# Causal mask of an attention: added by TensorE in PSUM, or selected by Pool on the probabilities

## The diff under test

TensorE adds the mask: after each score matmul of a step in `DIAG`, a second matmul accumulates `maskb` (through the identity) on the 128 columns of the diagonal block. Pool's selection and its semaphore are gone, and the sums wait for the exponentials in every step.

```diff
-        a_mask = Steps(sem("masked"), [f"{2 * s + p}" for s in DIAG for p in range(2)])
...
                         ins = pe.matmul(st[:, hh, off:BANK], ka[0:AUG + PARTS, q, hh, P * j:P * (j + 1)],
-                                        qa[0:AUG + PARTS, q, hh, BANK * c + off:BANK * (c + 1)], start=True, stop=True)
+                                        qa[0:AUG + PARTS, q, hh, BANK * c + off:BANK * (c + 1)], start=True, stop=s not in DIAG)
+                        if s in DIAG:
+                            ins = pe.matmul(st[:, hh, off:off + P], maskb[:], identb[:], start=False, stop=True)
                     ins.then_inc(a_st.sem, 1)
...
-                    if s in DIAG:
-                        pe.wait_ge(a_mask.sem, a_mask.by(str(2 * s + 1), u))
-                    else:
-                        pe.wait_ge(a_exp.sem, a_exp.by(str(2 * s + 1), u))
+                    pe.wait_ge(a_exp.sem, a_exp.by(str(2 * s + 1), u))
...
-            for steps in (f_pool, a_mask, row_of_ready):
+            for steps in (f_pool, row_of_ready):
...
                 for s in range(NS):
-                    c, j = STEPS[s]
-                    if s in DIAG:
-                        off = P * j - BANK * c
-                        for p in range(2):
-                            n = 2 * s + p
-                            alone(pool, a_exp.sem, a_exp.by(str(n), u), waited_pool)
-                            at = prob[:, n % 4, :, off:off + P]
-
-                            nc.gpsimd.affine_select(out=at, in_=at, compare_op=ALU.is_ge, fill=0.0, base=0,
-                                                    pattern=[[0, 2], [1, P]], channel_multiplier=-1).then_inc(a_mask.sem, 1)
-                    elif ahead and s == PLAIN[0]:
+                    if ahead and s == PLAIN[0]:
                         gather(b + 2, range(4 * q, 4 * q + 4))
```

## What the kernel has to compute

```python
scores = jnp.einsum('bhqd,bhkd->bhqk', q, k) * scale
causal = jnp.tril(jnp.ones((t, t), dtype=bool))
scores = jnp.where(causal[None, None], scores, -jnp.inf)
att = jax.nn.softmax(scores, axis=-1)
y = jnp.einsum('bhqk,bhkd->bhqd', att, v)
```

## Baseline

| | before |
|---|---|
| median of 3 executions | 2439.24 us (2433.74 to 2440.17) |
| profiled execution | 2435.16 us, span 2433.4 us |
| mean granted TensorE clock | 0.949 |
| TensorE matmul busy | 2151.2 us (88%) |
| VectorE busy | 1444.9 us (59%) |
| ScalarE busy | 980.0 us (40%) |
| Pool busy | 631.7 us (26%) |

### Profiler output for the unedited kernel

How to read it: one execution, slowest core, us unless ns; L and a number is a source line. 1 busy time by engine, 2 the same in 40 slices (tenths; PEclk the granted TensorE clock), 3 DMA queues, 4 the chain that set the end, 5 groups by cost and what they waited for, 6 DMA issues and landing times. The chain is left out here.

```text
span 2433.4 us, 33253 instructions
## 1 busy us (share of the span) xinstructions
PE 2151.2 (88%) x12485; PEld 1294.9 (53%) x12485; DVE 1444.9 (59%) x3137; ACT 980.0 (40%) x1437; POOL 631.7 (26%) x943
## 2 busy tenths in 40 slices
PE   5699999999999999999999999769959999999890
PEld 4334453453453453453453443448747777777680
DVE  3577768768768768768768774272212333332464
ACT  1316636636636636636636556421112222222110
POOL 2103213113113113113112112126750000000677
PEclk9769999999999999999999999879989999999995
DMA  3615414514514514514514522147562333232687
GB/s 107 132 29 119 107 56 98 145 48 102 145 55 95 145 57 93 145 57 93 145 57 89 128 56 80 59 139 228 197 216 98 129 108 119 98 108 87 213 260 210
DMA packets 185373, 283.10 MB, mean 116 GB/s; under 512 B 22940, under 2 KB 152604, under 8 KB 178972
## 3 DMA queue, kind: packets, MB, share of 16 engines
q1 hardware_dynamic: 170876, 245.30, 36.4%
q0 software_dynamic: 14336, 35.67, 4.9%
HBM read 145.79 MB, written 135.00 MB: 115 GB/s over the span
## 5 line engine op out<-in xcount | busy, mean ns | idle before, releaser
L1007 DVE TENSOR_REDUCE mx<-sm 128x1 f32<-128x512 f32 (+3 forms) x1536 | 763.5, 548 | 136.3 <-PE sm L600 128.9
L817 ACT ACTIVATE prob<-st 128x1024 f32<-128x1024 f32 (+3 forms) x768 | 581.4, 811 | 345.7 <-PE st L645 345.4
L597 PE MATMUL sm<-ka,qa 96*128 96x512 bf16 (+3 forms) x1536 | 483.8, 344 | 34.8 <-DMA ka<-qk_parts 16.5
L894 POOL TENSOR_SCALAR_AFFINE_SELECT prob<-prob 128x256 f32<-128x256 f32 x512 | 208.0, 413 | 788.4 <-ACT prob L817 784.1
L645 PE MATMUL st<-qa,ka 99*128 99x512 bf16 (+3 forms) x1536 | 373.8, 332 | 31.7 <-ACT prob L817 14.0
L597 PEld LDWEIGHTS sm<-ka,qa 96*128 96x128 bf16 x1536 | 146.0, 99 | 405.0 <-DVE mx L1007 302.0
L660 PE MATMUL pv<-prob,v 128*32 128x512 f32 (+3 forms) x3072 | 329.5, 501 | 1.4 <-POOL prob L894 1.0
L600 PE MATMUL sm<-maskb,identb 128*128 128x128 bf16 x1024 | 233.2, 229 | 0.0
L645 PEld LDWEIGHTS st<-qa,ka 99*128 99x128 bf16 x1536 | 128.5, 99 | 140.9 <-issue 38.0
L570 PE MATMUL st<-big,w_qk 128*128 128x512 f32 x384 | 166.7, 594 | 7.0 <-DVE big L974 7.0
L1658 DVE TENSOR_TENSOR e_in<-e_sil,gu 128x512 f32<-128x512 f32 x80 | 55.0, 687 | 192.4 <-ACT e_sil L1604 190.4
(11 more groups left out here) (190 smaller groups left out, 2751.0 us busy)
## 6 DMA issues: line engine op xcount, KB each, us to landing
qk_parts<-parts SPq DMA_DIRECT2D x64, 384.0 KB, 3.3
ka<-qk_parts SPq DMA_DIRECT2D x192, 128.0 KB, 7.7
queues<-zero SPq DMA_DIRECT2D x32, 640.0 KB, 3.6
xg<-queues SPq DMA_DIRECT2D x40, 512.0 KB, 4.2
expert_out<-eo SPq DMA_DIRECT2D x40, 512.0 KB, 2.9
qa<-qk_parts SPq DMA_DIRECT2D x32, 384.0 KB, 6.0
h_rows<-hx SPq DMA_DIRECT2D x8, 1024.0 KB, 4.6
qa<-qk_parts SPq DMA_DIRECT2D x32, 256.0 KB, 6.4
```

Source lines behind the costliest of these rows:

```text
L597: ins = pe.matmul(sm[:, max_bank(k), 0:w], qa[0:AUG, slot, hh, P * i:P * (i + 1)], ka[0:AUG, slot, hh, k0:k0 + w], start=True, stop=not diag)
L817: a(prob[:, n % 4, :, off:BANK], st[:, 2 * p:2 * p + 2, off:BANK], ACT.Exp).then_inc(a_exp.sem, 1)
L894: nc.gpsimd.affine_select(out=at, in_=at, compare_op=ALU.is_ge, fill=0.0, base=0, pattern=[[0, 2], [1, P]], channel_multiplier=-1).then_in ...
L1007: nc.vector.tensor_reduce(mx[:, hh, kk:kk + 1], sm[:, max_bank(k), 0:w], AX.X, ALU.max, negate=True).then_inc(m_dve.sem, 1)
```

## Timing with the edit

Slower: a run takes 1.5% more time than it did.

The changed kernel took 2473.03 us (median, 2470.8 to 2476.78), the kernel before 2439.51 us in the same comparison: a ratio of 1.0146 with a 95% interval of 1.0126 to 1.0167, so 33.5 us (31 to 41 by the interval) slower. The profiled execution after took 2471.04 us, with a span of 2469.2 us and a mean granted clock of 0.949, as before.

A forecast was written before the change was run, and what follows sets the result against it. The prediction took TensorE, closely followed by VectorE, to bound the attention stage. To about 2438 us it added 36 us for the matmuls, less about a microsecond for Pool's removed selection, and forecast 2475 us, range 2455 to 2495 us.

The forecast's parts named there:

- The price of one matmul: On TensorE: each of 1024 added 128x128 matmuls costs 0.06 us, the distance between starts; 61 us if all on the path.
- Which steps hide it: Of a unit's eight diagonal steps, three absorb the added matmuls in TensorE's waits, leaving 5/8 of 61 us paid.
- The other two paid steps: Steps 0 and 2 of a unit, among the five of eight diagonal steps paid at 0.06 us per added matmul.
- What the removal gives back: Pool's 512 selections, 208 us of work, are hardly on the path; removing them is worth about a microsecond.
- The last two units: Of 32 units, these have no maxima beside them and wait for the exponentials; added matmuls free there, a factor 30/32.
- the 36 of the sum: Cost of the added matmuls on TensorE in the attention stage: 61 x 5/8 x 30/32 = 36 us.
- The strongest way to the other side: VectorE limits most diagonal steps, TensorE's waits hide the added matmuls; time stays about 2438 us; chance within 0.3% 0.07.

## Review

### Why the prediction was right

The prediction was 2475 us, and the changed kernel took 2473.0, against 2439.5 before. The main cause of the 33.5 us is that TensorE executes 1024 more matmuls of 128x128 in a stage in which several of its steps have no slack, at 0.06 us each where nothing hides them. With these matmuls taken out again and no mask in their place the kernel took 2433.1 us. Against the kernel before as it ran beside it (2438.05 us), that is 5.0 us less: the removal of Pool's selection gave back 5.0 us, and the matmuls cost 33.5 + 5.0 = 38.5.

The steps of a unit are numbered 0 to 11; 0 to 3 and 8 to 11 are those on the diagonal, and each gets four masks, which is 0.24 us at 0.06 us each. A sequence has four units, and each of the 32 units runs these steps; in all but the last two, TensorE also computes blocks of maxima for a later unit, which VectorE reduces.

- **The price of one matmul.** It was read from the distance of the starts of successive narrow matmuls, 0.06 us, and not from their busy time of 229 ns. Right: in the steps 8, 9 and 10 of a unit the step grew by 0.24 us, in the changed kernel and also with the masks put into these three steps alone (384 matmuls, 2452.6 us, 14.6 more than before). With 360 matmuls of the same shape added to the blocks of maxima of these steps, and not to the scores, they grew by 0.22 us and the kernel took 2453.6 us. So it is the engine's time that costs, whichever result the matmul belongs to. The Trainium skill, page "TensorE: Matmul & The Clock Gate", section "Back-to-back issue gap", gives 56 ns as the gap of such a matmul in isolation and 81 ns for a sustained stream with weight loads; this trace, at 0.06 us, agrees with the former, although every matmul here has a weight load of its own.
- **Which steps hide it.** The prediction took steps 1, 3 and 11, behind which TensorE waited for VectorE's reductions, as absorbed and the other five as paid. Right in substance: steps 3, 11 and 1 (the last in second and fourth units alone; in the others it lies in one interval with step 0) added 2.2 us together, where the full price would have been 18 us (30 units x 2.5 steps x 0.24); steps 8 to 10 added 21.6 us, and 30 x 3 x 0.24 is 21.6. In step 1 the waits of 0.27 and 0.37 us for VectorE are where the masks went. With only the 640 masks outside steps 8 to 10 on TensorE the kernel was 10.9 us slower, and with the other 384 alone 14.6 us: the price depends on the step, not on the number.
- **The other two paid steps met their sum by luck.** Step 2 was charged 7.2 us and cost 4.9. Step 0 was charged 3.6 us in the second and fourth units of the sequences and cost 1.3: TensorE waits there for ScalarE's exponentials, 0.86 us before the change and 0.70 after it in 13 of these 15 units. The starts of the first units were charged 1.7 us and cost 1.9. The starts of the third units (steps 0 and 1) were charged 1.7 us and cost 5.3. Where the granted clock of such a start was nearly the same before and after, its eight masks cost 0.45 us (at 0.89) and 0.8 us (at 0.75); differences of 1.6 and 1.7 us stand where it was lower after, and of the clock the prediction says nothing. Together these were charged 14.2 us and cost 13.4.
- **What the removal gives back.** The prediction had about 1 us, from TensorE's waits for Pool (the row of 3072 products that it reads this from holds those of the four steps off the diagonal too, which changes nothing in the 1 us). This is the term that was mis-sized: with the selection gone and no mask in its place the kernel took 5.0 us less than before (2433.1 against 2438.05), and a selection that masks nothing took as long as the kernel before. Waits of one engine show only what it waited for directly. Pool also held up a VectorE operation on the way to the next unit's maxima, 353 ns beside the selection and 280 ns without. The Trainium skill, page "SBUF — State Buffer", section "SBUF: two separate sides", has VectorE and GpSimd exclude each other on a pair of ports where a VectorE operation has two inputs in SBUF and the GpSimd operation reads SBUF; the trace agrees, since the neighbouring operation with one input in PSUM took 279 ns in both. In the trace, 1.8 of the 5 us lie in the intervals behind that operation and 1.6 us in the last two units; where the rest lies stays open.
- **The last two units**, without maxima, were taken as free, and they were: apart from the start of the last sequence's third unit they were 0.4 us shorter than before. That start took 2.6 us more, with a mean granted clock of 0.66 in place of 0.79.
- **The total.** The matmuls cost 2.5 us more than the 36 of the sum, and the removal gave back 4 us more than the one microsecond that it had. These pull in opposite directions, so that the total came out 2 us off. The two profiled executions give 38.6 us in the attention and 36 us in their spans against 33.5 us in the medians; the one before, 2435.2 us, lies 4 us below its median.
- **The strongest way to the other side**, that VectorE limits most of the diagonal steps and hides everything, fell: VectorE's wait for TensorE grew by just the added 0.24 us in a late step, from 0.55 to 0.79 us. VectorE limits only about three of the eight.

### What to carry to other kernels

Before work is moved from an engine with time to spare to one that sets the pace, price it step by step: for each step see which engine waits for which, and charge the distance between successive starts of the same instruction wherever the receiving engine doesn't wait. A selection of 413 ns on an engine with time to spare was cheaper here than two matmuls of 0.06 us on the busy one. The waits for the relieved engine can show too little of what its relief gives back: here, taking the work alone away showed five times as much.

### What the runs showed that was not expected

From the second sequence on, the third unit starts behind the matmuls of the expert layer's gate, which write only 8 columns each, and there the granted clock is at its lower level of 1.2 GHz for a while. The gate's matmuls in the kernel before, then windows of the kernel before and after in the fourth sequence (busy us and instructions of PE, PEld, DVE, ACT and POOL, then the granted clock, the DMA share and GB/s):

```profile
800.91 3.63 PE L738 MATMUL st<-w_gate,yT 128*128 128x8 f32 x32
```

```profile
805.10:809.00 3.90, 3.83 (x17) 2.11 (x18) 2.01 (x5) 2.09 (x3) 0.81 (x2) 0.56 1.07 339
809.00:815.00 6.00, 5.96 (x57) 2.55 (x54) 5.53 (x17) 3.19 (x6) 2.44 (x6) 1.00 1.06 183
```

```profile
819.70:825.40 5.70, 5.65 (x27) 3.29 (x28) 2.97 (x8) 2.86 (x3) 0.00 (x0) 0.50 1.09 284
825.40:831.00 5.60, 5.60 (x61) 2.82 (x60) 4.43 (x13) 2.57 (x5) 0.00 (x0) 1.00 1.03 168
```

There an added mask costs 0.10 us, as the timeline after shows:

```profile
820.13 0.31 PE L647 MATMUL st<-identb,maskb 128*128 128x128 bf16 x1
820.23 0.63 PE L644 MATMUL st<-qa,ka 99*128 99x512 bf16 x1
```

How long the clock stays down differs from sequence to sequence in both kernels, and the length of the start follows it. The intervals from the last sums of the second unit to the first sums of the third, with their mean granted clock:

| sequence | before, us (clock) | after, us (clock) | difference, us |
|---|---|---|---|
| 2 | 16.06 (0.82) | 15.62 (0.89) | -0.4 |
| 3 | 15.19 (0.89) | 15.64 (0.89) | +0.45 |
| 4 | 15.18 (0.89) | 16.90 (0.80) | +1.7 |
| 5 | 16.06 (0.83) | 16.92 (0.80) | +0.9 |
| 6 | 15.27 (0.89) | 16.90 (0.80) | +1.6 |
| 7 | 12.81 (0.76) | 13.61 (0.75) | +0.8 |
| 8 | 11.37 (0.79) | 14.00 (0.66) | +2.6 |

At the same clock the eight masks of the interval cost 0.45 us (sequence 3, 0.89), and 0.8 us where the clock was low for a larger part (sequence 7, 0.76 and 0.75). The differences of 1.6 to 2.6 us stand where the clock was lower after the change. Whether the added masks keep the clock down, or it fell out so in these two executions, is not shown. Leaving the 64 masks of these starts to Pool gave 2470.6 us, which is 32.6 us above the kernel before in its own comparison, against 33.5: inside the spread of the runs.
